# Separable long convolution on one core: stage 1 by channels on four row groups of the array, in place of stage 1 by pairs of images on the whole array

**Profiler page.** How to read it: one execution, slowest core, us unless ns; L and a number is a source line. 1 busy time by engine, 2 the same in 40 slices (tenths; PEclk the granted TensorE clock), 3 DMA queues, 4 the chain that set the end, 5 groups by cost and what they waited for, 6 DMA issues and landing times.

```text
span 584.3 us, 11699 instructions
## 1 busy us (share of the span) xinstructions
PE 576.6 (99%) x3782; PEld 518.1 (89%) x3783; DVE 474.2 (81%) x734; ACT 272.8 (47%) x521; POOL 0.2 (0%) x4
## 2 busy tenths in 40 slices
PE   8899999999999999999999999999999999999997
PEld 3799999999999999999999999999999999999996
DVE  5588888888888888888888888888888888888885
ACT  2545545545545545545445445445445444444441
POOL 0000000000000000000000000000000000000000
PEclk9999999999999999999999999999999999999999
DMA  5899999999999999999999999999999999999943
GB/s 193 265 407 413 414 414 413 413 415 416 414 411 398 382 380 386 393 393 385 389 385 377 411 384 379 401 378 371 400 380 399 400 379 382 391 378 403 391 163 144
DMA packets 73767, 218.98 MB, mean 375 GB/s; under 512 B 7456, under 2 KB 24608, under 8 KB 73760
## 3 DMA queue, kind: packets, MB, share of 16 engines
q1 hardware_dynamic: 73760, 218.89, 97.8%
HBM read 151.56 MB, written 67.31 MB: 375 GB/s over the span
## 4 chain that ended last, share of the span: by engine, by line
PE 97%; DVE 1%; DMA 1%; issue 0%; SPq 0%; ACT 0%; DVEq 0%
PE psz L253 19%; PE psy L299 15%; PE psy L301 15%; PE psy L300 15%; PE psz L252 10%; PE psz L251 10%; PE psz L250 10%; DMA t_stage<-filters_reversed 1%; PE psy L228 0%; DVE turns L393 0%; DMA filters_reversed<-grow 0%; DVE rest L399 0%; DVE whole L396 0%; DVE reduced L402 0%; DVE y_out L450 0%
## 5 line engine op out<-in xcount | busy, mean ns | idle before, releaser
L352 ACT CAST z_hi<-psz 128x512 fp32r<-128x512 f32 x256 | 150.2, 587 | 288.5 <-PE psz L253 288.5
L433 DVE TENSOR_TENSOR z_lo<-psz,z_hi 128x512 fp32r<-128x512 f32 x256 | 176.5, 690 | 81.0 <-ACT z_hi L352 81.0
L450 DVE SCALAR_TENSOR_TENSOR y_out<-x_side,bias_bc,psy 128x512 f32<-128x512 f32 x256 | 190.1, 743 | 14.6 <-PE psy L301 0.5
L253 PE MATMUL psz<-t_raw,x_raw 128*128 128x128 f32 x1022 | 196.3, 273 | 0.0
L250 PE MATMUL psz<-t_hi,x_hi 128*128 128x256 f32 x511 | 175.1, 343 | 0.0
L299 PE MATMUL psy<-z_hi,t_hi 128*128 128x512 f32 x384 | 162.3, 423 | 0.0
L253 PEld LDWEIGHTS psz<-t_raw,x_raw 128*128 128x128 f32 x1022 | 158.6, 191 | 0.0
L301 PE MATMUL psy<-z_lo,t_hi 128*128 128x512 f32 x384 | 150.7, 393 | 0.0
L300 PE MATMUL psy<-z_hi,t_lo 128*128 128x512 f32 x384 | 150.0, 390 | 0.0
L252 PE MATMUL psz<-t_hi,x_lo 128*128 128x256 f32 x511 | 144.7, 283 | 0.0
L251 PE MATMUL psz<-t_lo,x_hi 128*128 128x256 f32 x511 | 143.9, 282 | 0.0
(11 more groups left out here) (33 smaller groups left out, 35.8 us busy)
## 6 DMA issues: line engine op xcount, KB each, us to landing
x_raw<-x_dram SPq DMA_DIRECT2D x128, 512.0 KB, 8.2
x_side<-x_turned_dram SPq DMA_DIRECT2D x128, 512.0 KB, 9.1
out_dram<-y_out SPq DMA_DIRECT2D x128, 512.0 KB, 7.4
t_stage<-filters_reversed SPq DMA_DIRECT2D x63, 256.0 KB, 8.7
nets<-networks SPq DMA_DIRECT2D x2, 194.0 KB, 2.5
t_stage<-filters_reversed SPq DMA_DIRECT2D x2, 128.0 KB, 3.3
decay_sb<-decay SPq DMA_DIRECT2D x1, 128.0 KB, 2.8
filters_reversed<-grow SPq DMA_DIRECT2D x4, 32.0 KB, 1.9
```

Of the source, the lines that this page charges most:

```text
L253: return pe.matmul(ps[:, 0:H], raw, t_raw[:, c, f, :], start=False, stop=True)
L352: nc.scalar.copy(z_hi[:, s, :, a, :], psz[:, s, a, :, :]).then_inc(z_hi_done, 1)
L433: nc.vector.tensor_tensor(z_lo[:, s, :, a, :], psz[:, s, a, :, :], z_hi[:, s, :, a, :].bitcast(F32), ALU.subtract).then_inc(z_lo_done, 1)
L450: nc.vector.scalar_tensor_tensor(out=y_out[:, q, a, :, :], in0=x_side[:, side_slot(q), a, :, :], scalar=scale, in1=psy[:, s, a, :, :], op0 ...
```

**Old kernel.**

| what | before |
|---|---|
| median of 3 runs | 588.37 us (587.4 to 588.58) |
| the profiled execution | 586.38 us |
| its span | 584.3 us |
| PE busy | 576.6 us (99%), 3782 instructions |
| PEld (weight loads) busy | 518.1 us (89%), 3783 instructions |
| DVE busy | 474.2 us (81%) |
| ACT busy | 272.8 us (47%) |
| granted TensorE clock | 1.00, all slices at full speed |
| moved by DMA | 218.98 MB, mean 375 GB/s |
| chain that ended last | PE 97%, DVE 1%, DMA 1% |

**Reference program.**

```python
# x: (4, 64, 256, 256) float32; hx, hy: one implicit filter of 256 taps per channel (a small sine network, times a decay)
k = jnp.einsum('ijk,imk->ijmk', hx, hy)[0]        # a rank-one 2D filter for each channel
k = jnp.transpose(k, (2, 0, 1))
fft_size = 2 * L
k_f = jnp.fft.rfft2(k, s=(fft_size, fft_size)) / fft_size
u_f = jnp.fft.rfft2(x.astype(jnp.float32), s=(fft_size, fft_size))
y = jnp.fft.irfft2(u_f * k_f, s=(fft_size, fft_size))[..., :L, :L]
out = y + x * bias[:, None, None]
```

**Modification.**

`KINDS`, with its second layout, goes away. Stage 1 now works on a whole channel at a time, all four images. `x_raw` holds in each group of 32 partitions the rows of one image, as eight pieces of 32 rows, and the Toeplitz matrix of stage 1 is loaded four times, 32 rows in each group of partitions, so that one loaded window, shifted by 32 columns for each piece, serves all of them. A matmul has 32 rows, and each image writes its own bank of `psz`. Piece `u` writes only the first 256 - 32u columns. The first two pieces are split in hi and lo and take three float32r products; the other six take one float32 product each. `psz` then holds one channel, and stage 1 of the next channel waits until all of it has been evacuated. Stage 2 keeps its matmuls, in the order of both pairs. The number of `x` elements split by ScalarE and VectorE for each channel falls from two 128x512 tiles to one. The bytes moved by DMA stay.

```diff
-KINDS = "TTTT"
-TURN = len(KINDS)
+TILE = 32
+SUBS = 8
+SPLIT = 2
+TURN = 4
...
-        x_raw = sb("x_raw", [P, PAIRS, 2, 2, S])
-        x_side = sb("x_side", [P, 2 * len(TURNED), 2, 2, S])
+        x_raw = sb("x_raw", [P, TURN, SUBS, S])
+        x_side = sb("x_side", [P, PAIRS, 2, 2, S])
         y_out = sb("y_out", [P, PAIRS, 2, 2, S])
-        x_hi = sb("x_hi", [P, 2, 2, S], F32R)
-        x_lo = sb("x_lo", [P, 2, 2, S], F32R)
-        z_hi = sb("z_hi", [P, 2, 2, 2, S], F32R)
-        z_lo = sb("z_lo", [P, 2, 2, 2, S], F32R)
-        z_raw = sb("z_raw", [P, 2, 2, S])
+        x_hi = sb("x_hi", [P, 2, SPLIT, S], F32R)
+        x_lo = sb("x_lo", [P, 2, SPLIT, S], F32R)
+        z_hi = sb("z_hi", [P, 2, 2, 2, 2, S], F32R)
+        z_lo = sb("z_lo", [P, 2, 2, 2, 2, S], F32R)
         t_stage = sb("t_stage", [P, TURN, 2, S])
         t_hi = sb("t_hi", [P, TURN, 2, S], F32R)
         t_lo = sb("t_lo", [P, TURN, 2, S], F32R)
-        t_raw = sb("t_raw", [P, TURN, 2, H])
+        t_raw = sb("t_raw", [P, TURN, S - SPLIT * TILE])
         psz = ctx.enter_context(nc.psum_tensor("psz", [P, 2, 2, 2, S], F32))
         psy = ctx.enter_context(nc.psum_tensor("psy", [P, 2, 2, 2, S], F32))
...
+                c, half = q // 2, slice(q % 2 * SUBS // 2, (q % 2 + 1) * SUBS // 2)
+                src = x[bass.ds(TURN * i + c, 1), q % 2, :, :].rearrange("o p e -> p (o e)")
+                sp.dma_start(x_raw[:, c, half, :].rearrange("p u j -> p (u j)"), src).then_inc(x_landed[c], 16)
...
+            def load_t_x(i, c, landed):
+                src = bass.AP(grev.tensor, (TURN * i + c) * GROW, [[0, IMAGES], [1, TILE], [1, S]])
+                sp.dma_start(t_stage[:, c, 0, :], src).then_inc(landed, 16)
+            def load_t_y(i, c):
+                src = bass.AP(grev.tensor, (C + TURN * i + c) * GROW, [[1, P], [1, S]])
+                sp.dma_start(t_stage[:, c, 1, :], src).then_inc(t_landed[c], 16)
...
-            def product(ps, hi, lo, raw, c, f):
-                pe.matmul(ps, hi, t_hi[:, c, f, :], start=True, stop=False)
-                pe.matmul(ps, hi, t_lo[:, c, f, :], start=False, stop=False)
-                pe.matmul(ps, lo, t_hi[:, c, f, :], start=False, stop=False)
-                return pe.matmul(ps[:, 0:H], raw, t_raw[:, c, f, :], start=False, stop=True)
-            def first_unit():
-                ps, j = psz[:, 0, 0, 0, :], slice(0, P)
-                pe.wait_ge(first_hi, 1)
-                pe.matmul(ps, x_hi[:, 0, 0, j], t_hi[:, 0, 0, :], start=True, stop=False)
-                pe.matmul(ps, x_lo[:, 0, 0, j], t_hi[:, 0, 0, :], start=False, stop=False)
-                pe.wait_ge(first_raw, 1)
-                pe.matmul(ps[:, 0:H], x_raw[:, 0, 0, 1, j], t_raw[:, 0, 0, :], start=False, stop=False)
-                pe.wait_ge(first_split, 1)
-                pe.matmul(ps, x_hi[:, 0, 0, j], t_lo[:, 0, 0, :], start=False, stop=True)
-            def stage1(i, pair, first=False):
-                q = pair % PAIRS
-                s, c = q % 2, q // 2
-                pe.wait_ge(x_split, PAIRS * i + pair + 1)
+            def for_images(bank, jc, u, x_part, t_part, at, start, stop):
+                n = S - TILE * u
+                for g in range(IMAGES):
+                    rows = slice(TILE * g, TILE * g + TILE)
+                    mm = pe.matmul(bank[:, g // 2, g % 2, jc, 0:n], x_part[rows, u, jc * P:jc * P + P],
+                                   t_part[rows, at + TILE * u:S + at], start=start, stop=stop)
+                return mm
+            def stage1(i, c, first=False):
+                k, s = c % TURN, c % 2
+                bank = psy if first else psz
+                hi, lo, raw = x_hi[:, s], x_lo[:, s], x_raw[:, k]
+                pe.wait_ge(x_split, TURN * i + c + 1)
                 if first:
-                    first_unit()
-                elif q % 2 == 0:
-                    pe.wait_ge(t_split, TURN * i + pair // 2 + 1)
-                    pe.wait_ge(t_raw_done, TURN * i + pair // 2 + 1)
-                for a in range(2):
-                    for jc in range(1 if first and a == 0 else 0, 2):
-                        j = slice(jc * P, jc * P + P)
-                        mm = product(psz[:, s, a, jc, :], x_hi[:, s, a, j], x_lo[:, s, a, j],
-                                     x_raw[:, q, a, 1, j], c, 0)
-                    mm.then_inc(z_product, 1)
-            def stage2_data(i, q):
-                s, c = q % 2, q // 2
-                for a in range(2):
-                    pe.wait_ge(z_lo_done, 2 * PAIRS * i + 2 * q + a + 1)
-                    for ic in range(2):
-                        r = slice(ic * P, ic * P + P)
-                        mm = product(psy[:, s, a, ic, :], z_hi[:, s, 0, a, r], z_lo[:, s, 0, a, r],
-                                     z_raw[:, s, a, r], c, 1)
-                    mm.then_inc(y_product, 1)
-            def stage2_filter(i, q):
-                s, c = q % 2, q // 2
+                    pe.wait_ge(first_hi, 1)
+                else:
+                    pe.wait_ge(t_split, TURN * i + c + 1)
+                    pe.wait_ge(t_raw_done, TURN * i + c + 1)
+                    pe.wait_ge(z_lo_done, 2 * PAIRS // TURN * (TURN * i + c))
+                for jc in range(2):
+                    for u in range(SPLIT):
+                        for_images(bank, jc, u, hi, t_hi[:, k, 0, :], 0, u == 0, False)
+                        for_images(bank, jc, u, lo, t_hi[:, k, 0, :], 0, False, False)
+                    if first and jc == 0:
+                        pe.wait_ge(t_raw_done, 1)
+                    for u in range(SPLIT, SUBS):
+                        for_images(bank, jc, u, raw, t_raw[:, k, :], -SPLIT * TILE, False, False)
+                    if first and jc == 0:
+                        pe.wait_ge(first_split, 1)
+                    for u in range(SPLIT):
+                        mm = for_images(bank, jc, u, hi, t_lo[:, k, 0, :], 0, False, u == SPLIT - 1)
+                mm.then_inc(z_product, 1)
+            def stage2(i, c):
+                k, s = c % TURN, c % 2
                 far, near = slice(0, H), slice(H, S)
-                pe.wait_ge(z_lo_done, 2 * PAIRS * i + 2 * q + 2)
-                def terms(ps, taps, k, start, stop):
-                    hi, lo = t_hi[:, c, 1, taps], t_lo[:, c, 1, taps]
-                    pe.matmul(ps, hi, z_hi[:, s, k, :, :], start=start, stop=False)
-                    pe.matmul(ps, lo, z_hi[:, s, k, :, :], start=False, stop=False)
-                    return pe.matmul(ps, hi, z_lo[:, s, k, :, :], start=False, stop=stop)
-                terms(psy[:, s, 0, :, :], near, 0, True, True).then_inc(y_product, 1)
-                terms(psy[:, s, 1, :, :], far, 0, True, False)
-                terms(psy[:, s, 1, :, :], near, 1, False, True).then_inc(y_product, 1)
+                def terms(ps, q, taps, h, start, stop):
+                    hi, lo = t_hi[:, k, 1, taps], t_lo[:, k, 1, taps]
+                    pe.matmul(ps, hi, z_hi[:, s, q, h, :, :], start=start, stop=False)
+                    pe.matmul(ps, lo, z_hi[:, s, q, h, :, :], start=False, stop=False)
+                    return pe.matmul(ps, hi, z_lo[:, s, q, h, :, :], start=False, stop=stop)
+                for q in range(2):
+                    pe.wait_ge(y_done, 4 * (TURN * i + c) + 2 * q + 2)
+                    terms(psy[:, q, 0, :, :], q, near, 0, True, True).then_inc(y_product, 1)
+                    terms(psy[:, q, 1, :, :], q, far, 0, True, False)
+                    terms(psy[:, q, 1, :, :], q, near, 1, False, True).then_inc(y_product, 1)
             stage1(0, 0, first=True)
-            pe.wait_ge(t_split, 1)
-            pe.wait_ge(t_raw_done, 1)
             def iteration(i, last):
-                for q in range(PAIRS):
-                    if not last or q + 1 < PAIRS:
-                        stage1(i, q + 1)
-                    if KINDS[q // 2] == "D":
-                        stage2_data(i, q)
+                for c in range(TURN):
+                    if not last or c + 1 < TURN:
+                        stage1(i, c + 1)
                     else:
-                        stage2_filter(i, q)
+                        pe.wait_ge(z_lo_done, 2 * PAIRS // TURN * (TURN * i + c + 1))
+                    stage2(i, c)
             with pe.Fori(0, ITERS - 1) as i:
                 iteration(i, False)
...
+            def split_x(i, c):
+                k = c % TURN
+                act.wait_ge(x_landed[k], 32 * (i + c // TURN + 1))
+                nc.scalar.copy(x_hi[:, c % 2, :, :], x_raw[:, k, 0:SPLIT, :]).then_inc(x_hi_done, 1)
+            def evacuate(i, c, bank):
+                act.wait_ge(z_product, TURN * i + c + 1)
+                for q in range(2):
+                    for a in range(2):
+                        nc.scalar.copy(z_hi[:, c % 2, q, :, a, :], bank[:, q, a, :, :]).then_inc(z_hi_done, 1)
...
+            def split_z(i, c, bank):
+                for q in range(2):
+                    for a in range(2):
```

(177 more changed lines are left out.)

**Forecast.** TensorE was taken as the bound: 64 channels of 8.78 us are 562 us, plus about 26 us of ramp and tail. Stage 1 saving 0.13 us a channel, 8 us in all, gave 579 us, range 552 to 625.

**Outcome.** Slower: a run takes 16.3% more time than it did.

| what | before | after |
|---|---|---|
| median | 587.88 us (4 runs, 586.45 to 588.58) | 684.0 us (4 runs, 681.43 to 685.2) |
| ratio to before, 95% interval | | 1.1633 (1.1605 to 1.166) |
| span of the profiled execution | 584.3 us | 679.4 us |
| PE busy | 576.6 us (99%) | 591.8 us (87%) |
| moved by DMA, mean rate | 218.98 MB, 375 GB/s | 219.10 MB, 322 GB/s |

A forecast was written before the change was run, and what follows sets the result against it.

The forecast's parts named there:

- TensorE bounds the kernel: Whole kernel: TensorE, 99% busy, sets the time at 8.78 us a channel; DMA needs 8.24 us at 413 GB/s.
- four row groups side by side: Stage 1: the four instructions of a slot, on four groups of rows, run side by side, 18 slots a half.
- The strongest way to the other side: Stage 1: loads or issue of four groups don't fully overlap, 20 ns more for 36 slots, 0.7 us a channel, about 620 us.
- the slower side: Whole kernel: the change makes it slower, chance 0.44, against 0.49 faster and 0.07 the same.
- small pieces cost as much as 128 columns: Stage 1: weight loads keep pieces of 96, 64 and 32 columns from passing faster than 128 columns, about 0.11 us.
- Its price for 128 columns: Stage 1: loading weights for 128 columns occupies a row group for about 0.11 us, an estimate.
- Stage 1 was put at 4.4 us a channel: Stage 1: 2.14 us a half, 4.3 a channel, plus about 0.1 for changes of array shape, against 4.48 before.
- The float32 pieces: Stage 1: pieces of 192 to 32 columns take 1.18 us a half by columns, 1.51 with the weight-load bound.
- the float32r slots: Stage 1: six float32r slots take 0.63 us a half by columns alone.
- The gain of 0.13 us a channel in the forecast: Stage 1: 0.2 us gained, about 0.1 lost to changes of array shape; 64 x 0.13 us is 8 us.
- a start and tail like those of before: Outside the steady part: ramp and tail of about 26 us, as in the kernel before.
- the forecast's columns alone: Stage 1: if only columns set the time, 3.6 us a channel instead of 4.48; DMA would then limit at 553 us.

**Why the prediction was wrong.**

The prediction was 579 us, 552 to 625, slightly faster. Measured were 684.0 us against 587.88.

**The main cause.** The matrix of stage 1 has to stand in SBUF four times, once for each image, and the change loads it with one DMA whose source has an outermost dimension of 4. That DMA lies on 4 of the 16 DMA engines: the packets below 512 B rose by 240, which is 4 for each of the 64 such loads, less 16 for one load of 128 rows that fell away. With four DMAs of 32 rows, the same bytes on all 16 engines, the changed kernel took 609.94 us instead of 684.0, so the spread is worth 74 of the 96 us there, and still 57 (657.47 to 600.62 us) when the loads of `x` are issued one channel earlier. The kernel before with only this form of load (the repeated rows make it another product, of the same cost) took 636.95 us against 588.44.

The Trainium skill, "DMA: Bandwidth & Descriptors", section "Why a DMA increments its semaphore by 16 and not by 1", gives the rule for the spread: the largest number of engines up to 16 that divides the slowest dimension of both sides. The count of packets agrees with it for three shapes, 4 engines with an outermost dimension of 4, and 16 with 32 and 128 rows.

How four engines cost that much is only in part explained. A channel moves 3.41 MB, of which 3.28 MB are even, 205 KB an engine; the four engines carry 33 KB more, 238 KB, which is 9.2 us at 414 / 16 = 25.9 GB/s (an estimate from the rate before). The kernel before with the uneven load needs 48.5 / 64 = 0.76 us a channel more than its 8.78, 9.5 us, so the bytes of the four engines account for about half of it. The rest was not separated from the stall of SyncE's next issue behind that load (2.88 us instead of 0.35 us): both came and went together. In the changed kernel itself that issue is not on the chain; there the landing of `x`, 12 us against 10.2 with the load spread out, carries the cost.

**The step that failed: TensorE bounds the kernel, as DMA can move 413 GB/s and 3.4 MB a channel need only 8.24 us.** The prediction took the rate from the trace before and the bytes from the diff, saw that the bytes stayed, and looked no further at the new load. The rate was 329 GB/s in the same stretch, and TensorE fell from 97% of the chain to 9%. A rate read from a trace holds for the shapes in that trace.

**A step that was missing: how far ahead the loads are.** By pairs, a load of `x` had three channels of time from its issue to the point where its landing holds up the next sum; by channels it has two. In the changed kernel that made 20.06 us of chain for two channels, 12 us of it landing. The two causes work together: the uneven load makes the landing long, and the short loop turns this into time. With the loads issued one channel earlier and the uneven load kept, the kernel took 657.47 us; with the even load and the short loop, 609.94 us; with both mended, 600.62 us, 9.3 us less. The waits of TensorE for the evacuation of the single `psz`, 78.6 us on the page, were only where this surfaced: with both mended it had no such wait in the steady part, with `psz` as single as before. The new layout of `x` isn't a cause either: with it, and both mended, DMA moved the 384 to 391 GB/s that TensorE's pace asks for.

**Right: four row groups side by side.** Four matmuls on four groups took 0.29 us together and the next four started 0.12 us later, the distance of single matmuls of 256 columns before. The strongest way to the other side named in the prediction, groups that don't overlap and cost 20 ns more a slot, did not happen; the slower side, at 0.44, had another cause.

**Right in kind: small pieces cost as much as 128 columns.** Half a channel has six float32 pieces in two passes each. With its pieces of 96, 64 and 32 columns widened to 128 (which adds products that don't belong in the result), these twelve passes took 1.42 us as before the widening. The prediction had 1.51 with this bound and 1.18 by columns. Its price for 128 columns was 0.11 us, though the 62 ns for 64 columns that it read make 124 ns; the twelve passes took 118 ns each on average. That the weight load is what sets the bound stays its inference. The Trainium skill, "TensorE: Matmul & The Clock Gate", section "LDWEIGHTS (loading the stationary operand)", has a load's time go by its columns and not by its rows; its formula makes about 107 ns for 128 columns, an estimate. The trace agrees that rows don't count, as the loads of 32 rows last 189 ns in the profile and those of 128 rows 191 ns; these durations overlap and don't test the 107 ns.

**Mis-sized: stage 1 and the start.** Stage 1 was put at 4.4 us a channel and took 4.56 (4.48 before). The float32 pieces were 0.18 us cheaper than forecast (2 x 1.42 for 2 x 1.51) and the float32r slots dearer, 4.56 - 2.84 = 1.72 us for the 1.36 forecast with the change of shape; the first slot behind stage 2 alone took 0.22 us for 0.12. The gain of 0.13 us a channel in the forecast isn't what its terms give either, 4.48 - 4.28 - 0.1 = 0.1. And a start and tail like those of before were assumed. With DMA out of the way the kernel took 12.8 us more than before, of which 64 x 0.08 = 5.1 are stage 1. The rest lies outside the steady part. A wait of 3.2 us for the first evacuation and a granted clock of 0.83 between 20 and 40 us are in it; what each is worth was not measured. So even with the loads mended the change gains nothing. By the forecast's columns alone stage 1 would take 3.6 us a channel; the float32 pieces took 0.48 us more than that (2.84 for 2.36), and the float32r slots with the changes of shape 0.46 (1.72 for 1.26).

**What to carry to other kernels.**

When a load gets a new shape, look at its outermost dimension before its bytes, and check the count of small packets: on this nearly full DMA queue a load of 4 groups x 32 rows cost 48 to 74 us, where the forecast gain of the arithmetic was 8, and four loads of 32 rows were the remedy. When a unit of work grows (here from a pair to a channel), count again how many units lie between the issue of a load and its first wait. Small matmuls that each bring their own weights have a floor of about 0.12 us a slot here, however few columns they write.

**What was not expected of the hardware.**

- The issue right behind a DMA on 4 engines is held up: it took 2.05 to 3.05 us in the median in six kernels, against 0.35 us behind four DMAs of 32 rows. The medians of the changed kernel and of the one with four loads (ns min/median/max):

```profile
L166 SPq DMA_DIRECT2D t_stage<-filters_reversed x64: 335/3050/5005, 15.5 to 638.1; - x64
L167 SPq DMA_DIRECT2D t_stage<-filters_reversed x64: 351/352/442, 17.8 to 572.7; - x64
```

- The DMA share on the page nearly hides an uneven spread: 0.95 to 0.99 at 329 to 336 GB/s in the changed kernel, 1.02 to 1.03 at 388 to 413 GB/s before. The rate tells it.
- The two remedies don't add up: the earlier loads of `x` brought 26.5 us with the uneven load in place, and 9.3 us once it was even.
